# Top-p by bisection: the sign pass reads the relu pass's output, and the last tile is handed over at seven looks

### What is the reference?

```python
def _adj_from_feats(Xa, W1, W2, W3):
    logits = (Xa @ W1) @ W2 @ (Xa @ W3).T
    order = argsort(-logits, axis=1)
    csum = cumsum(softmax(take_along_axis(logits, order, 1), axis=1), axis=1)
    k_i = sum(csum < 0.9, axis=1) + 1          # entries kept in row i
    ...                                        # all others set to -inf
    return softmax(masked, axis=1)
for s in range(2):
    A = _adj_from_feats(Xa, W1, W2, W3)
    Xf = R @ Xf
    Xa = A @ Xa
    Z = Z + (Xf @ U1s[s] + Xa @ U2s[s])
```

### What does the change do?

The sign pass reads the bf16 output of the relu pass in place of the f32 tile with its bias, so its sum is the count itself and no longer the difference of two counts. It waits for the relu pass to end. The instruction that made the count from that difference (`tally`) goes. The sixth tile is handed over with seven looks left, not ten, so ScalarE does 15 of its looks, not 12. The ends of both steps stand in another order: in ScalarE's string the looks of tiles 4 and 5 alternate without copies between them up to the end of tile 4, and in VectorE's string the cut of tile 4 stands ahead of the last eight tests of its own last tile, not between handed tests. In step 1 VectorE takes the second maximum after one test, not three, and SyncE waits for the two loads of keys and queries before it issues the loads of the weights. Cuts and handed tests all compare with "greater".

```diff
-    {"kinds": "DAADDADDDAADDADD", "slots": "0123450340122345", "handed": 10,
+    {"kinds": "DAADDADDDAADDADD", "slots": "0123450340122345", "handed": 7,
...
      "act": (
...
          "2ER23C3EC4CC4CC3E3443R34C4EC334433443344CC3CC34455RCC4CC4C5C5445R5C4C45544554CC4CC55445R5C4C45544554"
-         "45544554CC4CC5544R4C4CCCCCRCCCCCCRCC"),
+         "4554455445544554455CCCC55RCCCCCCRCCCCCCRCC"),
      "dve": (
...
-         "ttttttMtttttttttttktttttKtttttttttttttttttkttttttttttttttttttttttkhhhhhKhhhhhK"),
+         "ttttttMtttttttttttktttttKtttttttttttttttttkttttttttttttttKttttttttkhhhhhhhK"),
...
-    {"kinds": "DAADDADADDADDADD", "slots": "0123450430312501", "handed": 10,
+    {"kinds": "DAADDADADDADDADD", "slots": "0123450430312501", "handed": 7,
...
-         "4ECC334R4V5C544q5C5C445CC54R455q44CC5544CC554R45544554455445544CC5544CC554R444CCCCRCCCCR"),
+         "4ECC334R4V5C544q5C5C445CC54R455q44CC5544CC554R4554455445544554455445544554455CCCC55RCCCCRCCCCR"),
      "dve": (
-         "MtttMtttMtttttMttttMttttttMtktMttttttttttMtttttttttttkttttttttttttttttttttttktttttttttttMttttMtttttt"
+         "MtMtttMtttttttMttttMttttttMtktMttttttttttMtttttttttttkttttttttttttttttttttttktttttttttttMttttMtttttt"
          "KtkttttttttttttKtttttMtttttkttttttttttttttttMtttMtttMkttttttttttttttttttttttkttttttttttttttttKtttttt"
-         "kMttMtttttKtttttttttttttttkttttttttttttttttttttttkhhhhhKhhhhhK"),
+         "kMttMtttttKtttttttttttttttkttttttttttttttKttttttttkhhhhhhhK"),
...
                 if s == 1:
                     sp.dma_start(KT[kk, :], kq_dram[q, :]).then_inc(kq_in, 16)
                     sp.dma_start(QT[kk, :], kq_dram[kk, :]).then_inc(kq_in, 16)
+                    sp.wait_ge(kq_in, 32)
...
                 def look(k, m, e):
-                    i, u = sca[k], m % 2
+                    i, u = sca[k], m // 2 % 2
                     if e % 2 == 0:
                         act.wait_ge(nmid_ready[k], e // 2 + 1)
-                    if m >= 2:
-                        act.wait_ge(sums_ready, m - 1)
-                    if u == 0:
-                        act.activation(junk_s[:, 0, :], expd[:, slot[i], :], ACT.Relu, bias=col(nmid, i),
+                        if m >= 4:
+                            act.wait_ge(sums_ready, m - 2)
+                        act.activation(junk_s[:, u, :], expd[:, slot[i], :], ACT.Relu, bias=col(nmid, i),
                                        accum_out=col(above, i)).then_inc(sums_ready, 1)
                     else:
-                        act.activation(junk_s[:, 1, :], expd[:, slot[i], :], ACT.Sign, bias=col(nmid, i),
-                                       accum_out=col(signs, i)).then_inc(sums_ready, 1)
-                        if m == 1:
-                            act.wait_ge(halves_ready, 1)
+                        act.wait_ge(sums_ready, m)
+                        act.activation(junk_s[:, u, :], junk_s[:, u, :], ACT.Sign,
+                                       accum_out=col(over, i)).then_inc(sums_ready, 1)
                         act.wait_ge(sums_ready, m + 1)
-                        act.activation(col(tally, i), col(signs, i), ACT.Identity, bias=halfN[:, 0:1],
-                                       scale=0.5).then_inc(tally_ready, 1)
-                        act.wait_ge(tally_ready, m // 2 + 1)
-                        act.activation(col(lack, i), col(tally, i), ACT.Identity, bias=col(enough, i),
+                        act.activation(col(lack, i), col(over, i), ACT.Identity, bias=col(enough, i),
                                        scale=col(nmid, i)).then_inc(lack_ready, 1)
...
-                    link(dve.scalar_tensor_tensor(junk[:, :], e, col(mid, i), e, ALU.is_ge, ALU.mult,
+                    link(dve.scalar_tensor_tensor(junk[:, :], e, col(mid, i), e, ALU.is_gt, ALU.mult,
```

More of the change, by code:

```diff
@@ L69 @@
          "ttXtKtttttttXkttttttttttKttMtttMtttttXttktttMttttttttttttXtttttttkXtttttttXtttttttttttttXttkttMKttMt"
-         "ttttttMtttttttttttktttttKtttttttttttttttttkttttttttttttttttttttttkhhhhhKhhhhhK"),
+         "ttttttMtttttttttttktttttKtttttttttttttttttkttttttttttttttKttttttttkhhhhhhhK"),
      "sp": (
-         "aaapyapyapyapxgjaypyapyapxgjyapyapxgjaypyapxgjxgjyapxgjxgjaypyapypxgyjpyxgjxgjPBxgjPBxgjPxgjPxgjxgjxgj")},
-    {"kinds": "DAADDADADDADDADD", "slots": "0123450430312501", "handed": 10,
+         "aaapyapyapyapxgjaypyapyapxgjyapyapxgjaypyapxgjxgjyapxgjxgjaypyapypxgyjpyxgjxgjPBxgjPBxgjPxgjPxgjxgjx"
+         "gj")},
+    {"kinds": "DAADDADADDADDADD", "slots": "0123450430312501", "handed": 7,
      "pe": (
@@ L1321, in top_p_step @@
             pieces = self.sb(st, "pieces", [P, 3, D], BF16) if s == 0 else None
-            top, ntop, total, enough, mass, reach, mid, nmid, above, signs, tally, lack, kept, kinv = (
+            top, ntop, total, enough, mass, reach, mid, nmid, above, over, lack, kept, kinv = (
                 self.sb(st, name, [P, NT]) for name in (
-                    "top", "ntop", "total", "enough", "mass", "reach", "mid", "nmid", "above", "signs", "tally",
+                    "top", "ntop", "total", "enough", "mass", "reach", "mid", "nmid", "above", "over",
                     "lack", "kept", "kinv"))
-            halfN = self.sb(st, "halfN", [P, 1])
             halves = self.sb(st, "halves", [P, 1 + FINE])
@@ L1338, in top_p_step @@
             sums_ready = self.sem(st, "sums_ready")
-            tally_ready = self.sem(st, "tally_ready")
             lack_ready = self.sem(st, "lack_ready")
@@ L1699, in decide @@
                             pool.tensor_scalar(col(mid, i), col(nmid, i), -1.0, None, ALU.mult).then_inc(low_ready, 1)
-                pool.memset(halfN[:, :], N / 2.0)
                 for n in range(1 + FINE):
@@ L1759, in handed_test, with keep @@
                                                   col(mid, i), ALU.mult, ALU.add))
-                def keep(i, over=ALU.is_gt):
+                def keep(i):
                     e = expd[:, slot[i], :]
-                    link(dve.scalar_tensor_tensor(e, e, col(mid, i), e, over, ALU.mult, accum_out=col(kept, i)))
+                    link(dve.scalar_tensor_tensor(e, e, col(mid, i), e, ALU.is_gt, ALU.mult, accum_out=col(kept, i)))
                     dve.reciprocal(col(kinv, i), col(kept, i)).then_inc(kept_ready, 1)
@@ L1791, in _ @@
                             dve.wait_ge(low_ready, m + 1)
-                        keep(decided[m], ALU.is_ge)
+                        keep(decided[m])
     def mix_project_stage(self, nat, tr, u2_dram, nat_dram, y_dram, x_dram, x_new, adj_in, H, DH, w_dram, a1_dram,
```

### What did one profiled run look like?

The page is one execution under the profiler, slowest core; times in us unless marked ns, Lnnn a source line. Parts: engine busy times, 40 slices in busy tenths (PEclk is TensorE's granted clock), DMA queues, the critical chain, the costliest instruction groups (busy, mean ns, idle before and its releaser), DMA issues. The chain is left out here.

```text
span 4012.5 us, 55910 instructions
## 1 busy us (share of the span) xinstructions
PE 3447.6 (86%) x20136; PEld 2041.2 (51%) x20136; DVE 3285.9 (82%) x5486; ACT 2812.9 (70%) x3711; POOL 1317.8 (33%) x1035
## 2 busy tenths in 40 slices
PE   7899999879899744889999848999997997989898
PEld 4799999434444322444444414378775443333333
DVE  4799998579999798599999875399996408999997
ACT  5799998459899998399989971377784325444443
POOL 0476443014445355044445342056550200000000
PEclk9999999889999876999999969999998998989989
DMA  7711110311111020311111005210001211111110
GB/s 242 261 45 34 30 34 13 98 45 50 51 42 45 25 76 28 109 48 37 32 40 40 14 6 181 115 23 22 20 21 48 75 41 58 48 45 40 53 37 16
DMA packets 167767, 229.14 MB, mean 57 GB/s; under 512 B 90578, under 2 KB 101744, under 8 KB 164240
## 3 DMA queue, kind: packets, MB, share of 16 engines
q1 hardware_dynamic: 148592, 182.94, 14.5%
q0 software_dynamic: 18896, 42.46, 3.3%
HBM read 150.19 MB, written 74.89 MB: 56 GB/s over the span
## 5 line engine op out<-in xcount | busy, mean ns | idle before, releaser
L1736 DVE SCALAR_TENSOR_TENSOR junk<-expd,mid 128x2048 bf16<-128x2048 f32 x440 | 1034.8, 2352 | 14.1
L594 ACT ACTIVATE steepz<-s1b,thr_h 128x512 bf16<-128x512 f32 (+1 forms) x928 | 774.3, 916 | 32.0 <-DVE A L665 20.8
L1624 ACT ACTIVATE junk_s<-expd,nmid 128x2048 bf16<-128x2048 f32 x244 | 486.5, 1994 | 5.3 <-POOL nmid L1690 2.7
L1627 ACT ACTIVATE junk_s<-expd,nmid 128x2048 bf16<-128x2048 f32 x244 | 486.6, 1994 | 0.0
L748 PE MATMUL acc<-V,B 128*128 128x198 bf16 x4096 | 443.1, 251 | 34.2 <-DVE B L667 13.6
L755 PE MATMUL acc<-V,adjT 128*128 128x99 bf16 (+1 forms) x5248 | 417.0, 218 | 0.3 <-issue 0.3
L2217 PE MATMUL psS<-KT,qs 64*128 64x512 f32 x1024 | 333.0, 684 | 74.3 <-DVE m L2318 69.5
L1688 POOL TENSOR_SCALAR reach<-above,lack 128x1 f32<-128x1 f32 x196 | 203.2, 1037 | 579.6 <-ACT lack L1635 579.2
L1690 POOL TENSOR_SCALAR nmid<-reach,steps,nmid 128x1 f32<-128x1 f32 x196 | 357.7, 1825 | 20.6
L755 PEld LDWEIGHTS acc<-V,adjT 128*128 128x128 bf16 x5248 | 341.1, 98 | 40.6 <-issue 1.4
L748 PEld LDWEIGHTS acc<-V,B 128*128 128x128 bf16 x4096 | 342.1, 99 | 38.0 <-issue 23.8
(11 more groups left out here) (309 smaller groups left out, 6433.7 us busy)
## 6 DMA issues: line engine op xcount, KB each, us to landing
rows<-in_adj_dram SPq DMA_DIRECT2D x16, 1024.0 KB, 8.7
s1b<-sT_dram SPq DMA_DIRECT2D x32, 512.0 KB
block<-adj_dram SPq DMA_DIRECT2D x32, 512.0 KB, 4.4
plain_table<-rows POOLq DMA_DIRECT2D x16, 512.0 KB, 8.0
adj_dram<-adjT POOLq DMA_DIRECT2D x4, 2048.0 KB, 21.2
veil_table<-fill POOLq DMA_DIRECT2D x64, 128.0 KB
y_dram<-yo SPq DMA_DIRECT2D x32, 256.0 KB, 2.0
step_dram<-xo SPq DMA_DIRECT2D x32, 256.0 KB, 2.0
```

The lines of the kernel that those rows point to most:

```text
L594: act.activation(steepz[:, m % RELUS, :], s1b[:, q % 4, :], ACT.Relu, bias=thr_h[:, u, 1, j:j + 1], scale=STEEP).then_inc(relu_ready, 1)
L1624: act.activation(junk_s[:, 0, :], expd[:, slot[i], :], ACT.Relu, bias=col(nmid, i), accum_out=col(above, i)).then_inc(sums_ready, 1)
L1627: act.activation(junk_s[:, 1, :], expd[:, slot[i], :], ACT.Sign, bias=col(nmid, i), accum_out=col(signs, i)).then_inc(sums_ready, 1)
L1736: link(dve.scalar_tensor_tensor(junk[:, :], e, col(mid, i), e, ALU.is_gt, ALU.mult, accum_out=found))
```

### How long did it take before?

| | us |
|---|---|
| median of three runs | 4013.73 |
| the profiled execution | 4014.29, span 4012.5 |
| step 0, VectorE's last cut ends | 1621.6 |
| step 1, VectorE's last cut starts | 2406.6 |
| VectorE's test "t", start to start | 2.67 |
| handed test "h", start to start | 2.91 |
| a cut, "k" or "K" | 2.35, about 2.5 with its reciprocal |
| ScalarE's look in one piece (1581.32 to 1586.05) | 4.73 |
| VectorE busy from 1400 to 1550 and from 1800 to 2200 | 97% of either stretch |
| four copies "C" at 1576.30, 1577.15 and 1580.38 | 0.59, 0.58 and 1.05 (two), after waits of 1.84 and 0.27 |

### What happened to the run time?

New time over old: 1.0086, so slower.

The changed kernel takes 4049.81 us (4041.93 to 4051.44, four runs) against 4013.61 us of the kernel before, run beside it: 1.0086 times the time before, 95% interval 1.0069 to 1.0104, 36.2 us slower. The profiled execution took 4050.03 us, its span is 4048.2 us.

The account below looks back on a forecast made before the run. VectorE was taken to set the pace, with fixed-order meetings with ScalarE deciding; plus 20 in step 0, plus 19 in step 1, less 7 returned, gave plus 32: 4046 us, 8 in 10 between 4024 and 4057.

Parts of the forecast that it names:

- Where VectorE would wait, and how long: At tile five's cut VectorE arrives near 1550, ScalarE's decision comes about 1593: some 43 us wait in place of 12.
- The forecast's picture of VectorE as back to back but for two waits per step: Where the change acts, VectorE sets the pace, waiting on ScalarE only at the handover, for 12.22 and 18.92 us.
- That most of a shorter look would be lost again: ScalarE's look shrinks from 4.73 to about 4.45 us; most is lost as its copies of a kept tile wait for VectorE.
- the 7 us that earlier looks, the earlier second tile and the ordered loads of step 1 were to give back: Looks ahead of both tails, and step 1's second tile and loads, may return 7 us in all.
- The ends themselves: Ends of both steps: step 0 ends near 1642, not 1621.7, plus 20; step 1 plus 19.
- The other side, a sign pass at half its time on bf16: ScalarE's sign pass takes half its time, tile five is decided 15 to 20 us sooner: about 4004 us; faster 0.08.

### Why was the prediction right, and where a step of it was wrong?

The main cause lies in the ends of the two steps. The new order has VectorE cut ScalarE's fifth tile ahead of eight tests, a cut of its own and all seven handed tests, and VectorE comes to that cut 42 and 47 us before ScalarE has decided the tile. In step 0 the tile is decided 9.0 us sooner than before, counted from the first test; it is the cut that has moved too far ahead. VectorE's waits for ScalarE's tiles grew from 31.6 to 89.2 us over both steps, while six handed tests of 2.9 us went, which leaves 40 us. The part that the change touches, from the first test of step 0 to the first row statistics of the stage behind step 1, grew by 41.6 us in the traces. With the ends of both steps and the handover put back, and the new look kept, the kernel took 4009.96 us, against 4009.34 us of the kernel before on the same chip, so the whole loss comes with the ends.

How the loss divides within the ends is shown only in part. With that one cut moved behind VectorE's own last cut the kernel took 4035.87 us, and 14.5 of the 41.6 us came back. VectorE then still waited 68.7 us for ScalarE. With the handover at seven looks kept and the old arrangement of the ends, 20.5 us remain (4029.68 us in all): the three more looks bring the handover of step 0 11.3 us later and the fifth tile's cut, which stands behind it, 10.8 us, and TensorE's work on the last tiles then delays the next step. How much of this another order could avoid was not tried.

**Where VectorE would wait, and how long: right.** The forecast counted 14 tests from a cut whose time the new order leaves alone (near 1550), and 16.5 looks, four copies and a result on ScalarE from a copy that has to wait for that same cut (about 1593). The wait came out at 41.9 us for a forecast of 43, and 47.3 for 47 in step 1. The count held because both engines' time at the earlier cut was fixed by VectorE itself, which in step 0 had no wait between 1395 and that cut. The forecast's picture of VectorE as back to back but for two waits per step was not exact: the 12.22 and 18.92 us are one wait in each step, and the kernel before also has waits of 20.3 us near 1374 to 1392 and of 17.6 us near 2219 to 2226, for logits and exponentials.

**That most of a shorter look would be lost again: right.** A look went from 4.73 to 4.44 us, start to start, as forecast (4.45). With the old ends the kernel was no faster for it, and the part that the change touches took 1592.6 us for 1592.9: ScalarE's copies of cut tiles, which need VectorE's cut, waited 129.7 us in place of 83.5. Some 4 us did reach VectorE's waits, and that run's new head of step 1 used up 2.9 of them. With the new ends the same look is worth more, about 12 us over both steps, since there VectorE waits for ScalarE (the new order with the old look took 4066.94 us).

**The step that failed: the 7 us that earlier looks, the earlier second tile and the ordered loads of step 1 were to give back.** Nothing came back. The ends themselves were forecast well: from VectorE's last cut that the new order leaves alone to its last cut of the step, step 0 took 20.4 us longer and step 1 19.5, for a forecast of 20 and 19. Ahead of that, step 0 was 0.3 us longer and step 1 1.0. The new look did shorten VectorE's waits in the middle of step 1 by 2.0 us, but the earlier second tile cost 2.9, as VectorE came to the second and third maximum before their logits were there. The first maximum of step 1 waited 38.9 us with the ordered loads, 38.5 before, and the piece between the steps was 0.5 us longer. That makes 41.6 us in all and not 32. With step 1's old head the kernel took 4047.71 us and the part that the change touches was 2.1 us shorter.

That the forecast time of 4046 us lies as near to the measured 4049.81 as it does is in part luck: in the profiled execution the unchanged stages behind took 6.5 us less than in the one of the kernel before. Those stages took 1556.6 to 1565.9 us in eight profiled executions of kernels that leave them alone, and in the six other kernels the measured difference followed that of the changed part within 2.3 us. So it is not shown that the change makes them shorter, and why they took less here stays open.

**What the forecast did not contain: TensorE's queue at the end of a step.** It took VectorE's last cut for the end of a step. That holds for the change itself, where the last cut lies 22.8 us behind the one ahead of it and the first maximum of step 1 follows 41.5 us later (41.0 before). It does not hold once cuts move together: with the old arrangement and the handover at seven looks, 8.3 us lie between the last two cuts, and the same piece took 50.1 us, since TensorE applies the tile before in 14.95 us first. All three runs that brought the last cut of step 0 forward and kept the handover at seven lost time there (45.3, 50.1 and 54.2 us in place of 41.5).

**The other side, a sign pass at half its time on bf16: it did not happen.** The pass takes 1910 ns in place of 1994 ns.

### What carries over to other kernels?

In a fixed order of work, put what waits for another engine behind the work that waits for nothing, and work out from the trace when each engine reaches the meeting points; that sum gave both waits of this change within 1.1 us. Work made faster on an engine that its own next wait holds up brings little: here some 71 us saved on ScalarE (an estimate, 244 looks of 0.29 us) shortened VectorE's waits by some 4 us with the old ends, and by about 12 us with ends in which VectorE waits for ScalarE. So measure such a gain in the order in which it will stand. At the end of a stage count the queue of the engine that still has to process the last tiles, not only the moment the last tile is ready.

### What did the runs show of the hardware?

A ScalarE sign pass over 128 x 2048 that reads bf16 and has no bias column takes 1910 ns, one that reads f32 with a bias column 1994 ns. Starting it only after the relu pass's sum is read costs little: the sign pass starts 2.13 us behind the start of the relu pass, where it started 1.99 to 2.00 us behind it before. So a look, which drops a 0.33 us tally, keeps most of that gain (4.73 to 4.44 us).

While VectorE waited in step 0, no matmul ran on TensorE: the granted clock was 0.50 from 1540 to 1590, that is 1.2 GHz. In the kernel before it was 0.50 from 1535 to 1575 too. The 32 matmuls of the first tile that TensorE applied after 60.27 us of waiting took 14.79 us, with a granted clock of 0.94 from 1600 to 1615; those of the next, with 1.00 from 1622 to 1637, took 13.90 us. Lines of TensorE's timeline of the changed kernel:

```profile
1596.46 3.76 PE L1454 MATMUL psT<-ident,expd 128*128 128x128 f32 x16 [60.27 <-DVE kinv L1758]
1600.02 14.79 PE L1480 MATMUL psX<-A,expd 128*128 128x512 f32 x32
...
1622.64 13.90 PE L1480 MATMUL psX<-A,expd 128*128 128x512 f32 x32
```
